# Hashed attention of an audio tower: masks in long stretches, and a block's own four tiles in two pairs

## The chip, the cores and the metric

The kernel runs on 1 core of one Trainium2 chip. The metric is the device time of one launch in microseconds (us). The time before is 5674.23 us, the median of 3 runs (5667.1 to 5680.59).

## The reference

Tokens (2 batches of 4,096) go through a linear layer, a layer norm and a GELU; then 16-head attention and a mixture of low-rank experts are added. The attention is the part that this case is about:

```
q = (x @ Wq.T + bq).reshape(B, S, H, Dh)          # Dh = 16, S = 4096
bits = (concat([q, 1]) . hyperplanes >= 0)        # 6 bits -> one of 64 buckets
scores = einsum('bhsd,bhtd->bhst', q, q) / sqrt(E)
same = (bucket[s] == bucket[t])
attn = softmax(scores * (62 + same))              # 63 inside a bucket, 62 outside
out = einsum('bhst,bhtd->bhsd', attn, v)
```

Each score is multiplied by 63 where the two tokens fall into the same bucket, else by 62.

## The kernel before

**Heads, pairs, blocks, steps.** For each of the 32 heads (batch times head) the tokens are sorted by bucket, so that equal buckets lie side by side. A loop runs over 16 pairs of heads; its body is written out for both heads. A head has 8 blocks of 512 queries, so a pair has 16 blocks, called 0 to 15 here. A block has 8 steps (0 to 7), each with four of the 32 key tiles of 128 tokens, so a pair has 128 steps. A step has two units of two tiles each: a unit is one PSUM area of 128 keys x 1,024 columns (two tiles against 512 queries). Three such areas are used in turn.

**The path of a unit.** PE multiplies keys by queries into the area (`fill`, L887; two units per step, issued two steps ahead), ACT takes the exponential into `work` (L743), and PE multiplies that by the values, four tiles at once (`values`, L898). A fill waits until ACT has read the area's last unit, three units earlier. The sums of a block are copied by DVE (`sums_copied`, L1308) in step 1 of the next block, folded by PE in the same step (L906), and divided by DVE in step 3 (`attended`, L1314, L1318).

**How the bucket factor gets in.** Tiles outside the block's own 512 tokens can share a bucket with a query only across the block's left or right edge. For these the factor comes out of the product itself: the upper 64 partitions of `keys` and `queries` carry parts masked by "is this token's bucket the one at the edge". DVE makes them for the next block during this one (class `Prep`): for seven stretches of 512 keys a mask (L1245, from the codes and two per-partition numbers) and a product (L1252), the own stretch (L1256), then masked queries (L1245, L1266) and the own queries (L1271, L1276). They are dealt over steps 0 to 6 by `pieces`. For the block's own four tiles DVE makes a 128 x 512 table of factors (`coefficient`, L1296) and multiplies the scores in PSUM by it (`own_scores`, L1304), ahead of the exponential. One own tile stands in each odd step (`key_tiles`), as the second tile of its first unit; ACT waits there for `diag_done`.

**The sort for the pair after.** In the first head of a pair DVE also does the counting for the next pair: `hot` (L1177) in the steps of block 2, `count` (a running sum, L1185 with its carry L1188) in those of block 3, `mask_counts` (L1197) in those of block 4; PE multiplies the results into ranks in steps 52 to 54 (block 6). POOL scatters and gathers rows with indirect DMAs (L636, L645).

**What sets the order.** Each engine runs its own list in the written order, and semaphores hold it back. DVE's list is written by `head_pair`: per step a table or an own product, then sums or division, then a piece of the preparation, then a piece of the sort. A DVE instruction that waits holds everything behind it. SP issues the loads of queries, keys and codes, one block ahead.

Of the kernel before, what the change touches and what calls it, by code (L numbers as in the profile page):

```python
# [22 lines left out]
BANK = 512  # L23
# [67 lines left out]
def audio_tower(nc, x_t, w_tok, gamma, beta, wq_t, bq, wv_t, bv, hyper, hyper_b, base_w_t, base_b, lora_a, lora_b,  # L91
# [12 lines left out]
    with ExitStack() as ctx:  # L104
# [262 lines left out]
        MASKS = [2 + (c > 0) + (c < CHUNKS - 1) + CHUNKS - 1 for c in range(CHUNKS)]  # L367
# [37 lines left out]
        def _(sp):  # L405
# [146 lines left out]
            load_queries(0, 0)  # L552
            with sp.Fori(0, PAIRS) as pair:
                for g in range(PAIR_CHUNKS):
                    odd, c = g // CHUNKS, g % CHUNKS
                    h = pair * 2 + odd
                    sp.wait_ge(exp_done, pair * UNITS + (g * CHUNK_UNITS + 4))
                    if c < CHUNKS - 1:
                        load_queries(odd, c + 1, (lambda: sp.wait_ge(rank_psum, pair + 1)) if g == 1 else None)
                    else:  # L560
                        load_queries(1 - odd, 0)
                        key_base(0, turned_pay[:, 1 - odd, :], key_base_in[0])
# [12 lines left out]
                    if g == 1:  # L575
                        load_codes((pair * 2 + 2) & (ALL_HEADS - 1))
# [113 lines left out]
        def _(act):  # L690
# [84 lines left out]
        def _(pe):  # L775
# [90 lines left out]
            def ranks(nth, first, last):  # L866

                if first == 0:
                    pe.wait_ge(starts_ready, nth + 1)
                    pe.wait_ge(counts_masked, nth * CHUNKS + CHUNKS)  # L870
# [107 lines left out]
        def _(dve):  # L978
# [193 lines left out]
            def hot(nth, k):  # L1172

                cols = slice(k * BANK, (k + 1) * BANK)
                if k == 0:
                    dve.wait_ge(codes_in, nth * 32 + 32)
                dve.tensor_scalar(hots[:, cols], hots[:, cols], bucket_col[:, 0:1], None, ALU.is_equal).then_inc(hot_made, 1)  # L1177

            def count(nth, k):

                cols = slice(k * BANK, (k + 1) * BANK)
                dve.wait_ge(hot_made, nth * CHUNKS + (k + 1))
# [11 lines left out]
            def mask_counts(nth, k):  # L1194
                cols = slice(k * BANK, (k + 1) * BANK)
                dve.wait_ge(counted, nth * CHUNKS + (k + 1))
# [19 lines left out]
            class Prep:  # L1216

                def __init__(self, pair, g):
# [3 lines left out]
                    self.base = MASKS_BEFORE[g]  # L1222

                def made(self, ins):
                    ins.then_inc(mask_made, 1)
                    self.n += 1
                    dve.wait_ge(mask_made, self.pair * PAIR_MASKS + (self.base + self.n))

                def begin(self, ahead):

                    if ahead is not None:
                        dve.wait_ge(exp_done, ahead)
# [9 lines left out]
                def edge(self, where, cols):  # L1242

                    m = mask[up, self.n % 2, :]
                    self.made(dve.tensor_scalar(m, codes[up, self.odd, cols], bounds[up, self.odd, where, self.c:self.c + 1], eye_sb[up, SHIFT:SHIFT + 1],  # L1245
                                                ALU.is_equal, ALU.max))
                    return m

                def other_keys(self, k):
                    cols = slice(k * BANK, (k + 1) * BANK)  # L1250
                    m = self.edge(LEFT if k < self.c else RIGHT, cols)
                    dve.tensor_tensor(keys[up, self.par, cols], m, turned_pay[up, self.odd, cols], ALU.mult)  # L1252

                def own_keys(self):
                    cols = slice(self.c * BANK, (self.c + 1) * BANK)
                    self.made(dve.tensor_scalar(keys[up, self.par, cols], codes[up, self.odd, cols], bucket_col[up, 0:1], GAIN, ALU.is_equal, ALU.mult))  # L1256

                def loaded(self):
# [4 lines left out]
                def edge_queries(self, where):  # L1263
                    m = self.edge(where, slice(self.c * BANK, (self.c + 1) * BANK))
                    to = queries[up, self.par, where, :]
                    dve.tensor_tensor(to, to, m, ALU.mult)  # L1266

                def own_queries(self):
                    cols = slice(self.c * BANK, (self.c + 1) * BANK)
                    to = queries[up, self.par, OWN, :]  # L1270
                    self.made(dve.tensor_scalar(to, codes[up, self.odd, cols], bucket_col[up, 0:1], NEAR, ALU.is_equal, ALU.subtract))  # L1271
                    nth = self.pair * CHUNKS + self.g // 2
                    dve.wait_ge(base_in[self.par], nth * 32 + 32)
                    if self.c < 2:
                        dve.wait_ge(key_base_in[self.par], (self.pair * 2 + self.odd) * 48 + 48)
                    dve.tensor_tensor(to, to, nu_b[up, self.par, :], ALU.mult).then_inc(prep_ready, 1)  # L1276
                    assert self.n == MASKS[self.c]

                def pieces(self, ahead):

                    others = [k for k in range(CHUNKS) if k != self.c]
                    edges = [w for w, there in ((LEFT, self.c > 0), (RIGHT, self.c < CHUNKS - 1)) if there]
                    yield lambda: (self.begin(ahead), self.other_keys(others[0]))
                    yield lambda: self.other_keys(others[1])
# [201 lines left out]
```

## Time and profile before

| | before |
|---|---|
| median of 3 runs | 5674.23 us |
| profiled execution | 5664.33 us |
| its span | 5662.5 us |
| mean granted TensorE clock in it | 0.933 |
| busy: PE, DVE, ACT, POOL | 89%, 75%, 71%, 40% |
| stages: input layers, attention loop, experts | slices 1 to 4, 5 to 38, the last ones |

A slice is a fortieth of the span, 141.6 us. The busy time of PE is modelled for pipelined matmuls, so a busy share says less than the distance between the starts of equal pieces of work. In the loop the fold (L906) stands once in each block at the same place, and the distance from fold to fold is the time of a block.

### The profile page before, as it was taken

Reading aid. Unit: us, or ns where it says so; the run is one execution under the profiler, and the core shown is the slowest. Engines: PE = TensorE matmul, PEld = TensorE weight load, DVE = VectorE, ACT = ScalarE, POOL = GpSimd, SP = SyncE. Lnnn points to the kernel's source line nnn. Section 1 sums busy time; section 2 is a strip of 40 time slices with the busy share of each in tenths; the row PEclk is TensorE's granted clock in tenths of the full one; section 3 lists DMA queues with packets and bytes.
Section 4 is the critical chain, followed back from the end, with each engine's and each line's share of the span. In section 5 each row is a group of like instructions: output and inputs, shape, how many; then the busy total and the mean of one; then the engine's idle time right before and its main releaser. Section 6 shows DMA issues by size and latency. Waiting matters only on the chain.

```text
span 5662.5 us, 99529 instructions
## 1 busy us (share of the span) xinstructions
PE 5012.6 (89%) x29906; PEld 1611.2 (28%) x29906; DVE 4257.2 (75%) x10040; ACT 4032.9 (71%) x4291; POOL 2277.2 (40%) x2346
## 2 busy tenths in 40 slices
PE   6772599999999999999999989898989898999599
PEld 4441122222222222222222222222222222222266
DVE  5554587878787878787888888888888888878433
ACT  2221487888888788878887878787878787878411
POOL 2210344453535353535353626253544444444211
PEclk8775799999999999999999999999999999999787
DMA  5775433333434343333343334333333333333100
GB/s 72 83 81 63 76 66 70 57 72 60 73 63 73 61 73 63 65 67 68 62 73 60 72 59 74 61 68 67 69 62 71 62 65 64 65 70 60 38 26 33
DMA packets 1020012, 366.18 MB, mean 65 GB/s; under 512 B 872487, under 2 KB 990306, under 8 KB 1008738
## 3 DMA queue, kind: packets, MB, share of 16 engines
q1 hardware_dynamic: 952900, 316.28, 33.4%
q0 software_dynamic: 66560, 43.12, 4.2%
q8 instruction: 275, 4.51, 0.4%
q14 instruction: 277, 2.27, 0.1%
HBM read 127.63 MB, written 86.52 MB: 38 GB/s over the span
## 4 chain that ended last, share of the span: by engine, by line
PE 45%; DVE 25%; issue 15%; ACT 7%; DMA 3%; SPq 3%; POOL 1%; DVEq 1%; ACTq 0%; POOLq 0%
PE psum L898 19%; PE psum L887 19%; DVE mask L1245 8%; ACT work L743 6%; DVE psum L1304 4%; DVE counts L1185 3%; DVE coeff L1296 2%; PE psum L906 2%; SPq L428 2%; DMA pay_rows<-turned_pay 2%; DVE hots L1177 1%; PE psum L968 1%; PE psum L962 1%; DMA code_rows<-keys 1%; DVE keys L1252 1%
## 5 line engine op out<-in xcount | busy, mean ns | idle before, releaser
L743 ACT ACTIVATE work<-psum 128x1024 f32<-128x1024 f32 x4096 | 3853.0, 1037 | 873.5 <-DVE psum L1304 675.5
L887 PE MATMUL psum<-queries,keys 128*128 128x512 f16 x8192 | 2265.3, 388 | 345.7 <-ACT work L743 198.2
L898 PE MATMUL psum<-work,v_op 128*32 128x512 f32 x16384 | 2221.8, 615 | 0.2 <-ACT work L743 0.2
L887 PEld LDWEIGHTS psum<-queries,keys 128*128 128x128 f16 x8192 | 609.0, 101 | 2607.0 <-ACT work L743 2126.8
L1245 DVE TENSOR_SCALAR mask<-codes,bounds,eye_sb 64x512 f16<-64x512 f16 x2248 | 982.9, 437 | 389.9 <-ACT work L743 308.1
L636 POOL DMA_INDIRECT pay_sorted<-payload,rank_put x1056 | 1046.0, 991 | 322.1 <-issue 322.1
L645 POOL DMA_INDIRECT att_tok<-att_sorted,rank_get x1024 | 1008.9, 985 | 307.3 <-issue 307.1
L1304 DVE SCALAR_TENSOR_TENSOR psum<-psum,coeff 128x512 f32<-128x512 f32 x1024 | 714.9, 698 | 171.4 <-PE psum L887 150.2
L1252 DVE TENSOR_TENSOR keys<-mask,turned_pay 64x512 f16<-64x512 f16 x1799 | 761.3, 423 | 61.3
L898 PEld LDWEIGHTS psum<-work,v_op 128*32 128x32 f32 x16384 | 325.4, 109 | 888.3 <-issue 676.2
L625 POOL TENSOR_TENSOR payload<-side_cols,one 128x64 f16<-128x64 f16 x33 | 12.1, 368 | 1402.3 <-DMA payload<-pay_rows 1273.3
L1296 DVE TENSOR_SCALAR coeff<-codes,key_code 128x512 f16<-128x512 f16 x1024 | 382.6, 374 | 47.2 <-issue 32.2
L632 POOL TENSOR_TENSOR pace<-pace 1x1 f32<-1x1 f32 x65 | 13.5, 208 | 692.6 <-DVE rank_put L1206 389.0
L906 PEld LDWEIGHTS psum<-fold,sums 128*128 128x128 f32 x2048 | 280.0, 199 | 41.3 <-issue 3.8
L906 PE MATMUL psum<-fold,sums 128*128 128x32 f32 x2048 | 259.1, 272 | 0.8 <-DVE sums L1308 0.8
L606 POOL TENSOR_TENSOR rstd<-var_e,neg_half 128x4 f32<-128x4 f32 x48 | 48.7, 1015 | 503.6 <-DVE var_e L995 503.6
L1308 DVE COPY sums<-psum 128x512 f32<-128x512 f32 x256 | 176.5, 690 | 43.2 <-PE psum L898 29.5
L1266 DVE TENSOR_TENSOR queries<-queries,mask 64x512 f16<-64x512 f16 x449 | 190.8, 425 | 15.3
L1185 DVE TENSOR_TENSOR_SCAN counts<-hots,carry,one 128x512 f16<-128x512 f16 x136 | 182.9, 1344 | 3.7
L710 ACT ACTIVATE turned_pay<-work 128x1024 f16<-128x1024 f32 x16 | 16.9, 1056 | 212.3 <-DVE work L1043 212.3
L1276 DVE TENSOR_TENSOR queries<-queries,nu_b 64x512 f16<-64x512 f16 x257 | 108.7, 423 | 14.0 <-DVE queries L1271 0.2
L799 PE MATMUL psum<-work,codes 128*128 128x512 f32 x128 | 89.6, 864 | 24.8 <-ACT work L701 24.8
(145 smaller groups left out, 2295.5 us busy)
## 6 DMA issues: line engine op xcount, KB each, us to landing
queries<-turned_pay SPq DMA_DIRECT2D x514, 96.0 KB
payload<-pay_rows SPq DMA_DIRECT2D x34, 1024.0 KB, 6.8
codes<-side_rows SPq DMA_DIRECT2D x33, 1024.0 KB, 4.7
pay_rows<-turned_pay SPq DMA_DIRECT2D x64, 512.0 KB, 11.9
hots<-code_rows SPq DMA_DIRECT2D x34, 512.0 KB
pay_sorted<-payload,rank_put POOLq DMA_INDIRECT x1056
keys<-turned_pay SPq DMA_DIRECT2D x65, 256.0 KB
keys<-turned_pay SPq DMA_DIRECT2D x130, 128.0 KB
```

The source lines that it names most:

```text
L636: pool.indirect_dma_start(pay_sorted, bass.IndirectOffsetOnAxis(rank_put[:, odd, t:t + 1], 0), payload[:, t, :].bitcast(UINT16), None).the ...
L645: pool.indirect_dma_start(att_tok[:, t, :], None, att_sorted, bass.IndirectOffsetOnAxis(rank_get[:, odd, t:t + 1], 0)).then_inc(gathered[t ...
L743: act.activation(work[:, n % P_SLOTS, half * UNIT:(half + 1) * UNIT], x_slot[SLOT_OF[u]], ACT.Exp, scale=FAR * SCORE).then_inc(exp_done, 1)
L887: mm = pe.matmul(x_slot[SLOT_OF[u]][:, j * BANK:(j + 1) * BANK], keys[:, c % 2, t * P:(t + 1) * P], queries[:, c % 2, side(c, t), :], star ...
L898: mm = pe.matmul(acc[c % 2][32 * j:32 * (j + 1), :], v_op[:, odd, t, :], work[:, n % P_SLOTS, j * BANK:(j + 1) * BANK], start=(step == 0), ...
L906: mm = pe.matmul(acc[par][:, i * 32:(i + 1) * 32], sums[:, i * P:(i + 1) * P], fold[:, :], start=True, stop=True)
L1185: dve.tensor_tensor_scan(counts[:, cols], hots[:, cols], one32[:, 0:1].broadcast_to((P, BANK)), carry[:, min(k, 1):min(k, 1) + 1], ALU.add ...
L1245: self.made(dve.tensor_scalar(m, codes[up, self.odd, cols], bounds[up, self.odd, where, self.c:self.c + 1], eye_sb[up, SHIFT:SHIFT + 1], A ...
L1252: dve.tensor_tensor(keys[up, self.par, cols], m, turned_pay[up, self.odd, cols], ALU.mult)
L1266: dve.tensor_tensor(to, to, m, ALU.mult)
L1296: dve.tensor_scalar(coeff[:, n // 2 % 2, :], codes[:, odd, c * BANK:(c + 1) * BANK], key_code[:, odd, t:t + 1], FAR, ALU.is_equal, ALU.add ...
L1304: dve.scalar_tensor_tensor(x, x, 1.0 / FAR, coeff[:, n // 2 % 2, :], ALU.mult, ALU.mult).then_inc(diag_done, 1)
```

## The change

**Own tiles.** They stand in steps 1 and 5 of a block, two as the first unit (both halves of the area). DVE makes the two halves of the factor table one after the other into one table, and multiplies 128 x 1,024 scores with one instruction; ACT waits for it twice per block, not four times.

**Masks.** The key masks are written straight into `keys`, in one or two long stretches of 4,096 columns together, at step 0. Two products of 2,048 columns with the turned payload follow at steps 2 and 4; the own stretch is overwritten at step 6. The query masks (both edges) stand at step 4, one product for both at step 5.

**Start of the preparation.** It waits for the score products that read the buffer last (`filled`), where it waited for the exponentials behind them. SP's query loads do the same.

**Sort.** `hot` and `mask_counts` work in four pieces of 1,024 columns, and the pieces of the sort are spread by three lists over blocks 0 to 5. SP loads the codes of the pair after next in block 7 (it loaded those of the next pair in block 1).

```diff
+HOTS_AT = [2, 8, 16, 24]
+COUNTS_AT = [6, 10, 14, 22, 30, 34, 38, 46]
+MASKS_AT = [18, 26, 40, 47]
...
-    at = step // 2 * 7 + step % 2 * 4
-    if step % 2:
-        return [others[at], own[step // 2], others[at + 1], others[at + 2]]
+    if step % 4 == 1:
+        at = step // 4 * 14 + 4
+        return own[step // 2:step // 2 + 2] + others[at:at + 2]
+    at = step // 4 * 14 + (4 * (step % 4) - 2 if step % 4 else 0)
...
-                    sp.wait_ge(exp_done, pair * UNITS + (g * CHUNK_UNITS + 4))
+                    sp.wait_ge(filled, pair * UNITS + (g * CHUNK_UNITS + 1))
...
-                    if g == 1:
-                        load_codes((pair * 2 + 2) & (ALL_HEADS - 1))
+                    if g == 7:
+                        load_codes((pair * 2 + 4) & (ALL_HEADS - 1))
...
-                        if n % 2 and half == 0:
-                            act.wait_ge(diag_done, pair * (STEPS // 2) + (n // 2 + 1))
+                        if n % 4 == 1 and half == 0:
+                            act.wait_ge(diag_done, pair * (STEPS // 4) + (n // 4 + 1))
...
-                def other_keys(self, k):
-                    cols = slice(k * BANK, (k + 1) * BANK)
-                    m = self.edge(LEFT if k < self.c else RIGHT, cols)
-                    dve.tensor_tensor(keys[up, self.par, cols], m, turned_pay[up, self.odd, cols], ALU.mult)
+                def key_masks(self):
+
+                    cut = self.own.stop if self.c else 0
+                    for where, cols in ((LEFT, slice(0, cut)), (RIGHT, slice(cut, SEQ))):
+                        if cols.stop > cols.start:
+                            self.keys_masked = self.in_edge(keys[up, self.par, cols], where, cols)
+
+                def key_rows(self, half):
+                    cols = slice(half * SEQ // 2, (half + 1) * SEQ // 2)
+                    self.wait(self.keys_masked)
+                    to = keys[up, self.par, cols]
+                    self.keys_made = self.mark(dve.tensor_tensor(to, to, turned_pay[up, self.odd, cols], ALU.mult))
...
-                    yield lambda: (self.begin(ahead), self.other_keys(others[0]))
-                    yield lambda: self.other_keys(others[1])
-                    yield lambda: (self.other_keys(others[2]), self.other_keys(others[3]))
-                    yield lambda: self.other_keys(others[4])
-                    yield lambda: (self.other_keys(others[5]), self.other_keys(others[6]))
-                    yield lambda: (self.own_keys(), self.loaded(), self.edge_queries(edges[0]))
-                    yield lambda: ([self.edge_queries(w) for w in edges[1:]], self.own_queries())
+                    yield lambda: (self.begin(read), self.key_masks())
                     yield lambda: None
+                    yield lambda: self.key_rows(0)
+                    yield lambda: None
+                    yield lambda: (self.query_masks(), self.key_rows(1))
+                    yield lambda: (self.edge_queries(), self.own_shift())
+                    yield lambda: (self.own_keys(), self.own_queries())
+                    yield lambda: None
...
-                x = x_slot[SLOT_OF[u]][:, BANK:]
-                dve.scalar_tensor_tensor(x, x, 1.0 / FAR, coeff[:, n // 2 % 2, :], ALU.mult, ALU.mult).then_inc(diag_done, 1)
+                x = x_slot[SLOT_OF[u]]
+                dve.scalar_tensor_tensor(x, x, 1.0 / FAR, coeff[:, :, :].rearrange("p a b -> p (a b)"), ALU.mult, ALU.mult).then_inc(diag_done, 1)
...
-                    if step % 2 == 0:
-                        coefficient(pair, n + 1)
-                    else:
+                    if n % 4 == 1:
                         own_scores(pair, n)
+                    elif n % 4 == 0 or n % 4 == 3:
+                        m = n + 1 if n % 4 == 0 else n + 2
+                        if m < STEPS:
+                            coefficient(pair, m, int(n % 4 == 0))
```

In DVE's list of before, steps 4 and 5 of block 3 read as follows: two masks with their products (L1245, L1252), a running sum with its carry (L1185, L1188), then the own product (L1304).

```order
L1245 TENSOR_SCALAR mask<-codes,bounds,eye_sb 64x512
L1227 REGISTER_ALU
L1252 TENSOR_TENSOR keys<-mask,turned_pay 64x512
L1245 TENSOR_SCALAR mask<-codes,bounds,eye_sb 64x512
L1227 REGISTER_ALU
L1252 TENSOR_TENSOR keys<-mask,turned_pay 64x512
L1182 REGISTER_ALU
L1185 SCALAR_TENSOR_TENSOR counts<-hots,carry,one 128x512
L1188 CAST carry<-counts 128x1
L1301 REGISTER_ALU
L1302 REGISTER_ALU
L1304 SCALAR_TENSOR_TENSOR psum<-psum,coeff 128x512
```

In the changed list the same place has the second factor table (L1319), the two query masks (L1255), the second long key product (L1269), then the own product (L1327), here of 1,024 columns.

```order
L1319 TENSOR_SCALAR coeff<-codes,key_code 128x512
L1255 TENSOR_SCALAR mask<-codes,bounds,eye_sb 64x512 x2
L1269 TENSOR_TENSOR keys<-keys,turned_pay 64x2048
L1324 REGISTER_ALU
L1325 REGISTER_ALU
L1327 SCALAR_TENSOR_TENSOR psum<-psum,coeff 128x1024
```

The running sum has left this place, and four short instructions on keys have become one long one.

A little further on, in steps 6 and 7 of block 3, the list of before has the last instructions of the preparation, a running sum, and the next own product.

```order
L1271 TENSOR_SCALAR queries<-codes,bucket_col 64x512
L1227 REGISTER_ALU
L1276 TENSOR_TENSOR queries<-queries,nu_b 64x512
L1182 REGISTER_ALU
L1185 SCALAR_TENSOR_TENSOR counts<-hots,carry,one 128x512
L1188 CAST carry<-counts 128x1
L1301 REGISTER_ALU
L1302 REGISTER_ALU
L1304 SCALAR_TENSOR_TENSOR psum<-psum,coeff 128x512
```

In the changed list a running sum (L1191) stands behind step 5's own product, then the two factor tables (x2), the next block's key masks in two stretches (L1255), and the own product of step 1 of block 4.

```order
L1191 SCALAR_TENSOR_TENSOR counts<-hots,carry,one 128x512
L1193 REGISTER_ALU
L1194 CAST carry<-counts 128x1
L1318 REGISTER_ALU
L1319 TENSOR_SCALAR coeff<-codes,key_code 128x512 x2
L1243 REGISTER_ALU
L1255 TENSOR_SCALAR keys<-codes,bounds,eye_sb 64x3072
L1255 TENSOR_SCALAR keys<-codes,bounds,eye_sb 64x1024
L1324 REGISTER_ALU
L1325 REGISTER_ALU
L1327 SCALAR_TENSOR_TENSOR psum<-psum,coeff 128x1024
```

Between these two own products lie four steps, and the key masks of the next block stand directly ahead of the second.

## Rows read from the trace of the kernel before

**Rows 1.** Page, parts 1 and 2: busy us by engine; DVE's tenths by slice.

```profile
PE 5012.6 (89%) x29906; PEld 1611.2 (28%) x29906; DVE 4257.2 (75%) x10040; ACT 4032.9 (71%) x4291; POOL 2277.2 (40%) x2346
...
DVE  5554587878787878787888888888888888878433
```

**Rows 2.** Page, costliest groups: busy, mean ns; idle before, and its main releaser.

```profile
L743 ACT ACTIVATE work<-psum 128x1024 f32<-128x1024 f32 x4096 | 3853.0, 1037 | 873.5 <-DVE psum L1304 675.5
```

**Rows 3.** Timeline of PE, an undisturbed block: start us, us, instruction, count.

```profile
2915.56 0.97 PE L906 MATMUL psum<-fold,sums 128*128 128x32 f32 x8
...
2916.37 0.59 PE L887 MATMUL psum<-queries,keys 128*128 128x512 f16 x2
2916.90 1.07 PE L898 MATMUL psum<-work,v_op 128*32 128x512 f32 x8
...
2918.86 1.07 PE L898 MATMUL psum<-work,v_op 128*32 128x512 f32 x8
...
2932.10 0.97 PE L906 MATMUL psum<-fold,sums 128*128 128x32 f32 x8
```

**Rows 4.** Timeline of PE, the folds (one per block) of that head pair.

```profile
2698.70 0.97 PE L906 MATMUL psum<-fold,sums 128*128 128x32 f32 x8
...
2735.11 0.97 PE L906 MATMUL psum<-fold,sums 128*128 128x32 f32 x8
...
2762.39 0.97 PE L906 MATMUL psum<-fold,sums 128*128 128x32 f32 x8
...
2796.43 0.97 PE L906 MATMUL psum<-fold,sums 128*128 128x32 f32 x8
...
2814.70 0.98 PE L906 MATMUL psum<-fold,sums 128*128 128x32 f32 x8
...
2948.63 0.97 PE L906 MATMUL psum<-fold,sums 128*128 128x32 f32 x8
```

**Rows 5.** Windows: length; busy (count) of PE, PEld, DVE, ACT, POOL; PEclk; DMA.

```profile
2146.00:2173.00 27.00, 19.76 (x103) 4.28 (x101) 24.49 (x51) 15.81 (x17) 1.19 (x1) 0.89 0.61 67
...
2241.00:2258.00 17.00, 16.99 (x107) 4.66 (x105) 14.00 (x34) 15.00 (x17) 13.04 (x14) 1.00 0.52 94
```

**Rows 6.** Timelines of PE, DVE, ACT around a product that came late.

```profile
2890.22 1.04 PE L887 MATMUL psum<-queries,keys 128*128 128x512 f16 x4
...
2894.15 0.61 PE L887 MATMUL psum<-queries,keys 128*128 128x512 f16 x2
2894.97 0.60 PE L887 MATMUL psum<-queries,keys 128*128 128x512 f16 x2 [0.21 <-ACT work L743]
...
2892.24 0.70 DVE L1304 SCALAR_TENSOR_TENSOR psum<-psum,coeff 128x512 f32<-128x512 f32 x1
...
2892.97 6.52 ACT L743 ACTIVATE work<-psum 128x1024 f32<-128x1024 f32 x7 [0.59 <-DVE psum L1304]
```

**Rows 7.** Page, costliest groups: DVE's and POOL's instructions.

```profile
L1245 DVE TENSOR_SCALAR mask<-codes,bounds,eye_sb 64x512 f16<-64x512 f16 x2248 | 982.9, 437 | 389.9 <-ACT work L743 308.1
L636 POOL DMA_INDIRECT pay_sorted<-payload,rank_put x1056 | 1046.0, 991 | 322.1 <-issue 322.1
...
L1304 DVE SCALAR_TENSOR_TENSOR psum<-psum,coeff 128x512 f32<-128x512 f32 x1024 | 714.9, 698 | 171.4 <-PE psum L887 150.2
L1252 DVE TENSOR_TENSOR keys<-mask,turned_pay 64x512 f16<-64x512 f16 x1799 | 761.3, 423 | 61.3
...
L1296 DVE TENSOR_SCALAR coeff<-codes,key_code 128x512 f16<-128x512 f16 x1024 | 382.6, 374 | 47.2 <-issue 32.2
...
L1185 DVE TENSOR_TENSOR_SCAN counts<-hots,carry,one 128x512 f16<-128x512 f16 x136 | 182.9, 1344 | 3.7
```

**Rows 8.** Groups by line, shapes apart: two longer instructions of DVE elsewhere.

```profile
L1430 DVE TENSOR_TENSOR work<-psum,hidden 128x1024 f32<-128x1024 f32 x16 | 19.6, 1225 | 24.1 <-PE psum L971 15.6 <-POOL hidden L684 8.5
...
L1106 DVE TENSOR_SCALAR work<-work 32x4096 f32<-32x4096 f32 x1 | 2.3, 2282 | 0.0
```

**Rows 9.** Line 1245 alone, a stretch with POOL busy: ns min/median/max.

```profile
L1245 DVE TENSOR_SCALAR mask<-codes,bounds,eye_sb x10: 415/417/612, 2240.7 to 2257.8; 64x512 f16<-64x512 f16 x10
```

More of the change, by code:

```diff
@@ L366, in audio_tower @@
         FIRST_LOADS, WEIGHT_LOADS = 3, 18
-        MASKS = [2 + (c > 0) + (c < CHUNKS - 1) + CHUNKS - 1 for c in range(CHUNKS)]
+        MASKS = [(c > 0) + (c < CHUNKS - 1) + 2 + (c > 0) + (c < CHUNKS - 1) + 1 for c in range(CHUNKS)]
         PAIR_MASKS = 2 * sum(MASKS)
@@ L552, in _ @@
             load_queries(0, 0)
+            sp.wait_ge(rank_psum, 1)
+            load_codes(2)
             with sp.Fori(0, PAIRS) as pair:
@@ L1222, in __init__, with mark, wait, begin @@
                     self.base = MASKS_BEFORE[g]
-                def made(self, ins):
+                    self.own = slice(self.c * BANK, (self.c + 1) * BANK)
+                    self.edges = [w for w, there in ((LEFT, self.c > 0), (RIGHT, self.c < CHUNKS - 1)) if there]
+                def mark(self, ins):
                     ins.then_inc(mask_made, 1)
                     self.n += 1
[L1227 to L1232, printed above, removed]
+                    return self.n
+                def wait(self, n):
+                    dve.wait_ge(mask_made, self.pair * PAIR_MASKS + (self.base + n))
+                def begin(self, read):
+                    if read is not None:
+                        dve.wait_ge(filled, read)
                     if self.c == 0:
@@ L1254, in own_keys, with in_edge @@
-                def own_keys(self):
-                    cols = slice(self.c * BANK, (self.c + 1) * BANK)
-                    self.made(dve.tensor_scalar(keys[up, self.par, cols], codes[up, self.odd, cols], bucket_col[up, 0:1], GAIN, ALU.is_equal, ALU.mult))
-                def loaded(self):
+                def in_edge(self, to, where, cols):
+                    return self.mark(dve.tensor_scalar(to, codes[up, self.odd, cols], bounds[up, self.odd, where, self.c:self.c + 1],
+                                                       eye_sb[up, SHIFT:SHIFT + 1], ALU.is_equal, ALU.max))
@@ L1259, in loaded, with query_masks, edge_queries @@
+                def own_keys(self):
+                    self.wait(self.keys_made)
+                    dve.tensor_scalar(keys[up, self.par, self.own], codes[up, self.odd, self.own], bucket_col[up, 0:1], GAIN, ALU.is_equal, ALU.mult)
+                def query_masks(self):
+                    for w in self.edges:
+                        self.queries_masked = self.in_edge(mask[up, w, :], w, self.own)
+                def edge_queries(self):
                     nth = self.pair * CHUNKS + self.g // 2
@@ L1261, in loaded, with own_shift @@
                     dve.wait_ge(shift_in[self.par], nth * 32 + 32)
[L1263 to L1266, printed above, removed]
+                    self.wait(self.queries_masked)
+                    both = slice(self.edges[0], self.edges[-1] + 1)
+                    to = queries[up, self.par, both, :]
+                    dve.tensor_tensor(to, to, mask[up, both, :], ALU.mult)
+                def own_shift(self):
+                    to = queries[up, self.par, OWN, :]
+                    self.shifted = self.mark(dve.tensor_scalar(to, codes[up, self.odd, self.own], bucket_col[up, 0:1], NEAR, ALU.is_equal, ALU.subtract))
                 def own_queries(self):
-                    cols = slice(self.c * BANK, (self.c + 1) * BANK)
-                    to = queries[up, self.par, OWN, :]
-                    self.made(dve.tensor_scalar(to, codes[up, self.odd, cols], bucket_col[up, 0:1], NEAR, ALU.is_equal, ALU.subtract))
                     nth = self.pair * CHUNKS + self.g // 2
@@ L1374, in head_pair @@
                             dve.memset(wait_carrier[:, :], 0.0).then_inc(acc_free, 1)
-            for k in range(CHUNKS):
-                hot(0, k)
+            for j in range(CHUNKS // 2):
+                hot(0, j)
             for k in range(CHUNKS):
@@ L1380, in _ @@
             total(0)
-            for k in range(CHUNKS):
-                mask_counts(0, k)
+            for j in range(CHUNKS // 2):
+                mask_counts(0, j)
             start_columns(0)
```

67 lines of the change are left out of this document (33 added, 34 removed).

## The prediction

> **What bounds the kernel now.** The page first: PE is busy for 89% of the span, DVE for 75%, and in the loop DVE's tenths change between 8 and 7 from slice to slice; a slice is about half a head pair, so every pair is alike, and its first head is the fuller one [rows 1]. Busy shares alone would make PE the bound. The groups say otherwise: ACT stood idle for 873.5 us ahead of its exponentials, 675.5 us of it until a product of L1304 was done [rows 2].
>
> The timeline gives the floor. In an undisturbed block the values of two neighbouring steps start 1.96 us apart (2916.90, 2918.86), and the fold delays the next fill by 0.81 us (2915.56 to 2916.37); fold to fold is 16.54 us, which is 8 x 1.966 + 0.81. Here PE waits for nobody [rows 3]. Against it I hold the folds of the whole pair. From block 1's to block 15's are 2948.63 - 2698.70 = 249.93 us for 14 blocks; at the floor they would take 231.56. One excess is PE's own: the stretch with the rank products lasts 2814.70 - 2796.43 = 18.27 us, 1.73 more. So 249.93 - 231.56 - 1.73 = 16.64 us per pair are waits, and 27.28 - 16.54 = 10.74 of them lie in one block, the one with the running sums (2735.11 to 2762.39) [rows 4]. In such a block of another pair DVE is busy for 24.49 of 27.00 us while the granted clock averages 0.89 (part of it at 1.2, the rest at 2.4 GHz); in an ordinary block DVE has 14.00 of 17.00 and the clock is 1.00 [rows 5]. DVE, in its order of instructions, is the bound in a few blocks and PE in the rest.
>
> How late may a product be? In one block an own fill ended at 2891.26 (2890.22 + 1.04). DVE began its product 0.98 later, at 2892.24, was done at 2892.94, and ACT began at 2892.97, 0.03 behind it and 1.71 behind the fill. PE's fill for the unit four further on began at 2894.97, 0.82 behind the one before it; two fills without a wait go 0.485 apart (half of 0.97). It was 0.335 late, so an exponential that begins up to 1.71 - 0.335 = 1.37 us behind the fill costs nothing [rows 6]. ACT's units follow each other by 0.91 ((6.52 - 1.04) / 6).
>
> **The change part by part.** Own product: two of 0.70 become one [rows 7]. A 128 x 1024 instruction of DVE that reads PSUM took 1.225 [rows 8]; I take 1.23, between 1.1 (the column rate alone) and 1.40 (two of today's). With DVE free, the exponential begins 0.04 + 1.23 + 0.03 = 1.30 behind the fill: 0.07 of cover in step 5. In step 1 the fold of 0.81 lies ahead of that fourth fill, so the third binds, which needs the exponential of the unit itself: limit 1.37 + 0.91 - 0.485 = 1.80, cover 0.5. So all hangs on DVE being free when the fill ends.
>
> Key masks: seven of 0.437 and seven products of 0.423 go, 6.0 us per block [rows 7]. For the masks that come the nearest row is an fp32 instruction of the same kind with 4,096 columns, 2.28 us, 0.52 ns a column beyond a fixed part of 0.15 [rows 8]. Sixteen-bit operands halve a column's cost in products with two tensors (0.423 in place of the 0.70 of 512 fp32 columns); I take the half here as well: 4096 x 0.26 = 1.07, and 0.28 fixed for each of two stretches (0.415 - 0.13), 1.6 us. The ends: 1.3 for one stretch, 3.5 for eight at today's price. A product of 2,048 columns is 0.423 + 3 x 0.25 = 1.2, at most 1.7. With the own products, DVE's work in a block sinks by 6.0 + 2.8 - 1.6 - 2.4 - 2.5 = 2.3 us.
>
> The wait for `filled`: let T be the end of step 5's own fill. The last fill of the block is five later: T + 0.485, 1.97, 3.455, 3.94, 5.42. Then the buffer is free and the masks may start.
>
> DVE's list, step 1 to step 5 (T: end of step 1's fill): product to 1.27, sums (as long as a 512-column product) to 2.0, long product to 3.25, in two blocks a running sum with carry, 1.56 with gaps, to 4.8; table 0.38 to 3.65 (5.2); the division waits for the fold (about 4.3) and ends by 5.0 (5.9); table 5.4 (6.3); two query masks 6.3 (7.2); long product 7.55 (8.45). The next own fill = 8.67. DVE is early in either case, so step 5's thin cover of 0.07 holds.
>
> Step 5 to step 1: product 1.27, edge queries 0.7 to 2.0, two short ones to 2.75, own queries to 3.2, running sum (six blocks) to 4.8, two tables to 3.95 (5.55), wait until 5.47, masks to 7.1 (7.2). Needed at 7.86 + 0.04. In three blocks 1,024 columns of `hot` follow, at most 0.97: 8.2, 0.3 late, under the cover of 0.5. No price.
>
> What moves for nothing: the sort's pieces, which lie behind own products with a microsecond to spare; SP's query loads start earlier than now; the loads of codes go from block 1 to block 7, behind query and key loads that take SP some 6 us of a block's 16.5, and are wanted two blocks later at the earliest (block 0 of the next pair is nine blocks off). SP's wait for the ranks in block 7 holds the rest of that block's query loads by about 2 us, and DVE wants those in step 5, some 10 us later; without that cover the miss is paid once per pair.
>
> A rule of the Trainium skill stands against long masks: "SBUF — State Buffer", section "Who interferes with whom", has a DVE instruction that takes both its ports and a GpSimd instruction shut each other out for the whole of the one that came first. By it, masks would stand behind POOL's indirect DMAs. The trace has that only in part: with POOL busy for 13.04 of 17.00 us [rows 5], ten masks took 0.415 to 0.612, median 0.417 [rows 9]. It is the second rival below.
>
> Sum: 16 pairs x 16.64 = 266 us. 5664.3 (the profiled execution) - 266 = 5398; the median of the runs is 9.9 above that execution, so 5408. The rest of block 15 and the first block's waits, under 0.5 us a pair, make it 5,405. The pair's turn-over, two blocks with restart, stays.
>
> **Rivals.** First, a product that outlasts its cover: DVE is free, but 1,024 columns take 1.40, and step 5 pays 0.10 in each of 256 blocks, 26 us: 5,431. If DVE also comes 0.5 late there, (0.17 + 0.5 - 0.07) x 256 = 154 in place of the 26: 5,559. For it: cover of 0.07 is next to nothing. Against: 1.225 was measured in PSUM.
>
> Second, a mask held by POOL: L636 takes 0.99 [rows 7]; masks would end at 5.47 + 0.96 + 1.6 = 8.05, 0.15 late, under the cover; in three blocks of a pair `hot` makes it 1.1 late, 0.6 above the cover: 0.6 x 3 x 16 = 29 us, 5,434. Rows 9's 0.2 speaks against so much.
>
> Third, slower than before: the 4,096-column masks run at one column a cycle, as fp32 from PSUM does (0.70 for 512, 1.03 ns a column beyond a fixed part). They take 4.2 + 2 x 0.28 = 4.8, end at 10.3, 2.4 late, 1.9 above the cover, in all 256 blocks: +486 - 266 = +220, some 5,890. It outweighs the gain from 266 / 256 = 1.04 above the cover on, a mask of 4.0 us. Against it: eight of today's masks take 3.5, and a long one should not be dearer.
>
> Fourth, the waits go and something else comes late that these rows do not show (a load, a queue, PE's clock under steadier work): half the gain, 5,540. The clock of 1.00 in a full block [rows 5] speaks against the last.
>
> **How the numbers follow.** Forecast 0.72, with its own range 5,390 to 5,430; first rival 0.13; second 0.05; third 0.04; fourth 0.06. The point is the forecast's, 5,405. Downwards the floor leaves little: 5,385, if the turn-over shrinks with it. Upwards I go into the first and second rivals, to 5,480; about 0.15 is left out. A difference of 0.2% (11 us) is what a measurement of this kernel tells from none. Faster by more: 0.93 (the first two rivals are faster too); within it 0.02; slower 0.05.
>
> **What would show it.** Right: fold to fold 16.5 to 16.7 us in blocks 1 to 5 and 8 to 14; the 1,024-column product near 1.23 us, begun within 0.1 of its fill in step 5; key masks of a block near 1.6 us in all; ACT's idle time put down to DVE below a fourth of 675.5; DVE's busy time near 3,600 us. Wrong: blocks of 17 us or more with the product late in step 5 (first rival), masks far above 1.6 us (second, third), or PE waiting for ACT where DVE was on time. If the masks take over 2.9 us, the sum fails at the step-1 cover.

## The result, and the profile after

The changed kernel takes 5396.44 us (median of 4 runs, 5393.40 to 5399.47) against 5670.66 us for the kernel before in the same comparison: a ratio of 0.9515, 95% interval 0.9498 to 0.9531. The forecast was 5,405. The profiled execution took 5395.58 us, 268.75 less than that of before.

A ledger by PE's folds says where the time went. From block 1's fold to block 15's, summed over the 16 pairs, it was 4000.7 us and is 3731.7: -269.0. The 15 turn-overs between pairs (block 15's fold to the next block 1's) went from 644.3 to 638.8: -5.5. The start up to the first fold gave 0.6; from the last fold to the end it is some 6 us longer (355.0, 361.1), which was not traced further. The turn-overs say nothing of the change: in the controls below, which differ from these two kernels in a load, they are 646.7 before and 649.4 after. The gain lies inside the pairs.

Parts 1, 2 and 4 of the page after (part 4 is the chain of work that ended last, by engine):

```profile
PE 4918.1 (91%) x29906; PEld 1622.0 (30%) x29906; DVE 3482.1 (65%) x6565; ACT 4052.2 (75%) x4291; POOL 2564.4 (48%) x2346
...
DVE  5554476767676767676767676767676767676233
...
PE 83%; DMA 4%; issue 3%; ACT 3%; SPq 3%; DVE 3%; POOL 1%; ACTq 0%; DVEq 0%; POOLq 0%
```

Against [rows 1], DVE's tenths in the loop fall from 7 and 8 to 6 and 7, and its busy time by 775 us. The chain is now PE's; before, DVE held 25% of it and PE 45%. The same line of the page before:

```profile
PE 45%; DVE 25%; issue 15%; ACT 7%; DMA 3%; SPq 3%; POOL 1%; DVEq 1%; ACTq 0%; POOLq 0%
```

PE's timeline after, the folds of one pair (blocks 1, 5, 6, 7 and 15 begin here):

```profile
2579.11 0.97 PE L912 MATMUL psum<-fold,sums 128*128 128x32 f32 x8
...
2645.25 0.97 PE L912 MATMUL psum<-fold,sums 128*128 128x32 f32 x8
...
2661.79 0.97 PE L912 MATMUL psum<-fold,sums 128*128 128x32 f32 x8
2680.06 0.97 PE L912 MATMUL psum<-fold,sums 128*128 128x32 f32 x8
...
2812.34 0.97 PE L912 MATMUL psum<-fold,sums 128*128 128x32 f32 x8
```

[Rows 4] had 249.93 us for these 14 blocks; here they take 2812.34 - 2579.11 = 233.23. The stretch with the rank products has 18.27; the other 13 take 16.53 or 16.54 each, which is the floor of [rows 3]. That holds in all 16 pairs. No wait of PE's on DVE is left there.

Windows after that are exactly one block long, one with running sums and an ordinary one (columns as in [rows 5]):

```profile
2628.72:2645.25 16.53, 16.53 (x105) 4.58 (x104) 14.41 (x25) 15.09 (x17) 0.00 (x0) 1.00 0.27 86
...
2779.27:2795.81 16.54, 16.54 (x106) 4.58 (x104) 10.95 (x19) 15.09 (x17) 7.23 (x9) 1.00 0.49 95
```

In place of 24.49 of 27 us, DVE's fullest block has 14.41 of 16.53, so two microseconds are free; PE shows no idle time, and the granted clock is 1.00 (2.4 GHz) in both.

The page's costliest groups after:

```profile
L749 ACT ACTIVATE work<-psum 128x1024 f32<-128x1024 f32 x4096 | 3872.2, 1039 | 578.3 <-DVE psum L1327 288.2
...
L651 POOL DMA_INDIRECT att_tok<-att_sorted,rank_get x1024 | 1183.1, 1155 | 307.3 <-issue 307.1
...
L1327 DVE SCALAR_TENSOR_TENSOR psum<-psum,coeff 128x1024 f32<-128x1024 f32 x512 | 631.1, 1233 | 598.8 <-PE psum L893 595.1
L1269 DVE TENSOR_TENSOR keys<-keys,turned_pay 64x2048 f16<-64x2048 f16 x514 | 629.7, 1225 | 8.0
```

The own product, 1,233 ns, now waits for PE (595.1 us). That is the turn of [rows 2, 7]: the one who is waited for has become the one who waits. The idle time of ACT that is put down to DVE is still 288.2 us; what it means is seen in the next view.

Timelines of PE, DVE and ACT after, around the own products of step 5 and of step 1:

```profile
2750.50 1.04 PE L893 MATMUL psum<-queries,keys 128*128 128x512 f16 x4
...
2758.36 1.04 PE L893 MATMUL psum<-queries,keys 128*128 128x512 f16 x4
...
2748.60 1.23 DVE L1269 TENSOR_TENSOR keys<-keys,turned_pay 64x2048 f16<-64x2048 f16 x1
2751.58 1.23 DVE L1327 SCALAR_TENSOR_TENSOR psum<-psum,coeff 128x1024 f32<-128x1024 f32 x1 [1.74 <-PE psum L893]
...
2757.05 1.55 DVE L1255 TENSOR_SCALAR keys<-codes,bounds,eye_sb 64x3072 f16<-64x3072 f16 x2 [1.99 <-PE psum L893]
2759.44 1.23 DVE L1327 SCALAR_TENSOR_TENSOR psum<-psum,coeff 128x1024 f32<-128x1024 f32 x1 [0.85 <-PE psum L893]
...
2752.84 7.44 ACT L749 ACTIVATE work<-psum 128x1024 f32<-128x1024 f32 x8 [0.68 <-DVE psum L1327]
2760.71 2.86 ACT L749 ACTIVATE work<-psum 128x1024 f32<-128x1024 f32 x3 [0.42 <-DVE psum L1327]
```

In step 5 the fill ends at 2751.54, the product begins 0.04 later, and ACT begins at 2752.84: 1.30 behind the fill. DVE had been free for 1.74 us. In step 1 the long masks end 0.85 us ahead of the product. ACT idles 0.68 + 0.42 = 1.10 us per block, 282 us over 256 blocks, nearly all of that 288; PE loses nothing by it.

Groups by line with shapes apart, after (the columns of [rows 8]): key masks and `hot`.

```profile
L1255 DVE TENSOR_SCALAR keys<-codes,bounds,eye_sb 64x4096 f16<-64x4096 f16 x65 | 88.2, 1357 | 32.0 <-PE psum L893 30.3
...
L1255 DVE TENSOR_SCALAR keys<-codes,bounds,eye_sb 64x1024 f16<-64x1024 f16 x64 | 35.3, 552 | 44.3 <-PE psum L893 44.3
...
L1183 DVE TENSOR_SCALAR hots<-hots,bucket_col 128x1024 f16<-128x1024 f16 x68 | 32.7, 485 | 2.1
```

From 1,024 to 4,096 columns a mask grows by 0.805 us: 0.26 ns a column, and 0.28 us that does not depend on them. That is the estimate of the prediction, on both terms.

### The profile page after: what moved, and what is told of

Its sections match the earlier page's. It is cut to its first block, busy times and chain, and to the rows that moved or that the text cites. A ratio compares the mean times of both kernels' runs of the same rounds, so it can differ in the third digit from the quotient of the medians.

```text
span 5393.8 us, 93719 instructions
## 1 busy us (share of the span) xinstructions
PE 4918.1 (91%) x29906; PEld 1622.0 (30%) x29906; DVE 3482.1 (65%) x6565; ACT 4052.2 (75%) x4291; POOL 2564.4 (48%) x2346
## 4 chain that ended last, share of the span: by engine, by line
PE 83%; DMA 4%; issue 3%; ACT 3%; SPq 3%; DVE 3%; POOL 1%; ACTq 0%; DVEq 0%; POOLq 0%
PE psum L904 37%; PE psum L893 36%; PE psum L912 4%; ACT work L749 2%; SPq L432 2%; DMA pay_rows<-turned_pay 2%; PE psum L974 1%; PE psum L968 1%; DMA code_rows<-keys 1%; PE psum L956 1%; SPq L433 1%; PE psum L977 1%; ACT turned_pay L718 1%; POOL pay_sorted L642 1%; POOL att_tok L651 1%
## 5 line engine op out<-in xcount | busy, mean ns | idle before, releaser
L749 ACT ACTIVATE work<-psum 128x1024 f32<-128x1024 f32 x4096 | 3872.2, 1039 | 578.3 <-DVE psum L1327 288.2
L893 PE MATMUL psum<-queries,keys 128*128 128x512 f16 x8192 | 2197.1, 384 | 169.7 <-DVE queries L1299 72.8
L651 POOL DMA_INDIRECT att_tok<-att_sorted,rank_get x1024 | 1183.1, 1155 | 307.3 <-issue 307.1
L642 POOL DMA_INDIRECT pay_sorted<-payload,rank_put x1056 | 1152.2, 1091 | 323.3 <-issue 323.3
L1327 DVE SCALAR_TENSOR_TENSOR psum<-psum,coeff 128x1024 f32<-128x1024 f32 x512 | 631.1, 1233 | 598.8 <-PE psum L893 595.1
L1269 DVE TENSOR_TENSOR keys<-keys,turned_pay 64x2048 f16<-64x2048 f16 x514 | 629.7, 1225 | 8.0
L1255 DVE TENSOR_SCALAR keys<-codes,bounds,eye_sb 64x4096 f16<-64x4096 f16 (+6 forms) x449 | 387.4, 900 | 268.3 <-PE psum L893 266.1
L1319 DVE TENSOR_SCALAR coeff<-codes,key_code 128x512 f16<-128x512 f16 x1024 | 357.1, 367 | 47.4 <-issue 35.2
L1337 DVE RECIPROCAL inv_den<-psum 128x4 f32<-128x4 f32 x256 | 46.5, 182 | 268.9 <-PE psum L912 268.9
L1255 DVE TENSOR_SCALAR mask<-codes,bounds,eye_sb 64x512 f16<-64x512 f16 x449 | 173.9, 425 | 8.5
L1191 DVE TENSOR_TENSOR_SCAN counts<-hots,carry,one 128x512 f16<-128x512 f16 x136 | 174.5, 1283 | 4.9
L1286 DVE TENSOR_TENSOR queries<-queries,mask 64x1024 f16<-64x1024 f16 (+1 forms) x257 | 164.1, 638 | 13.7 <-DMA nu_b<-side_rows 5.6
```

What stands on the lines that cost most here:

```text
L642: pool.indirect_dma_start(pay_sorted, bass.IndirectOffsetOnAxis(rank_put[:, odd, t:t + 1], 0), payload[:, t, :].bitcast(UINT16), None).the ...
L651: pool.indirect_dma_start(att_tok[:, t, :], None, att_sorted, bass.IndirectOffsetOnAxis(rank_get[:, odd, t:t + 1], 0)).then_inc(gathered[t ...
L749: act.activation(work[:, n % P_SLOTS, half * UNIT:(half + 1) * UNIT], x_slot[SLOT_OF[u]], ACT.Exp, scale=FAR * SCORE).then_inc(exp_done, 1)
L893: mm = pe.matmul(x_slot[SLOT_OF[u]][:, j * BANK:(j + 1) * BANK], keys[:, c % 2, t * P:(t + 1) * P], queries[:, c % 2, side(c, t), :], star ...
L1191: dve.tensor_tensor_scan(counts[:, cols], hots[:, cols], one32[:, 0:1].broadcast_to((P, BANK)), carry[:, min(k, 1):min(k, 1) + 1], ALU.add ...
L1255: return self.mark(dve.tensor_scalar(to, codes[up, self.odd, cols], bounds[up, self.odd, where, self.c:self.c + 1], eye_sb[up, SHIFT:SHIFT ...
```

## The experiments

Full-list theory: DVE's list between two own products is too long in many blocks of before, so masks and their early start carry the gain and each shift of DVE's work is paid beyond the covers. Its rival, burst theory: the waits come from the stacked sort alone. In the diffs `+` is the experiment; "the control" is c_after.

**Control.** c_after is the changed kernel and c_before the kernel before, with the transposing loads of the sorted payload replaced by plain ones, so that their scores are of other numbers; every kernel below shares that. The edit inside the loop:

```diff
-sp.dma_start_transpose(turned_pay[:, odd, :].bitcast(UINT16), pay_sorted)
+sp.dma_start(turned_pay[:, odd, :], filler)
```

> Control for all runs that follow: the changed kernel, with the transposing load of the sorted payload replaced by a plain load of the same size from a table of small numbers, so that the scores are of other numbers and the load is shorter; all runs share this. The load is used blocks later, so both theories expect the changed kernel's time, 5,385 to 5,410, and blocks of 16.53 us.

> The kernel before with the same replaced load. Both theories: the time before, 5,655 to 5,685.

Measured: 5396.72 us, ratio 0.9517 (0.9502 to 0.9533), blocks of 16.53 us; and 5664.03, 0.9994 (0.9985 to 1.0004). The plain loads leave the times as they were.

**The three parts, alone and together.** sort_only is before with the spread sort alone; masks_only has the new masks with the early start, on stacked sort and single own tiles; sort_stacked, masks_old (old masks and old waits) and own_single each take one part back from the control.

```diff
 sort_stacked
-HOTS_AT = [2, 8, 16, 24]
-COUNTS_AT = [6, 10, 14, 22, 30, 34, 38, 46]
-MASKS_AT = [18, 26, 40, 47]
+HOTS_AT = [16, 18, 20, 22]
+COUNTS_AT = [24, 25, 26, 27, 28, 29, 30, 31]
+MASKS_AT = [32, 34, 36, 38]
 masks_old
-    dve.wait_ge(filled, read)
+    dve.wait_ge(exp_done, ahead)
...
-    yield lambda: (self.begin(read), self.key_masks())
+    yield lambda: (self.begin(ahead), self.other_keys(others[0]))
 own_single
-    if step % 4 == 1:
+    if step % 2:
+        return [others[at], own[step // 2], others[at + 1], others[at + 2]]
```

> The kernel before with the sort spread alone (stretches of 1,024 columns, lists over blocks 0 to 5, codes loaded in block 7); masks, their start and the single own tiles as before. Full-list theory: DVE has only some 1.5 us to spare in an ordinary block of 16.5, so the 19 us of sort, 3.2 a block, turn one block of 27 us into six of about 18 to 18.5; 10 to 14 of the 16.6 us of waits per pair stay, 5,570 to 5,630. Burst theory: the waits came from the stacking of the sort in blocks 2 to 4 and go with it, 5,430 to 5,460.

> The changed masks and their start, but the sort in steps 16 to 38 (its running sums all in block 3) and single own tiles in odd steps. Full-list theory: DVE does some 12.5 us of block work and 12.4 us of running sums in block 3, so that block lasts 22 to 25 us (27.3 before) and the others 16.5 to 17; 6 to 9 us of waits per pair, 5,490 to 5,550. Burst theory: nearly nothing changes against before, 5,630 to 5,670.

> The changed kernel with the sort stacked again (steps 16 to 38, running sums in steps 24 to 31, block 3). Full-list theory: block 3 holds 12 + 12.4 us of DVE's work and lasts 24 to 25 us, blocks 2 and 4 stay at 16.5 to 17: 8 to 9 us per pair, 5,520 to 5,545. Burst theory: all but a little of the 266 us comes back, 5,620 to 5,660.

> The changed kernel with the masks and the start of the preparation of before (seven short masks and products, waiting for exponentials). Full-list theory: blocks 0 to 5 hold 14 to 15 us of block work and 3.2 of sort, over 16.5, and own products with their cover of 0.07 come late in step 5: 17.5 to 18.5 us in these six blocks, 17 in others, 8 to 14 us per pair, 5,520 to 5,620. Burst theory: the spread sort and the pairs keep the gain, 5,400 to 5,430.

> The changed kernel with single own tiles in odd steps (a 512-column product in each). List theory: DVE has 12.7 us of work in a block and up to 3.2 of sort, under 16.5, and a product of 0.70 has 0.6 us of cover in place of 0.07; but own products now also stand in steps 3 and 7, behind key masks, running sums and long products, so a few come late: 0 to 2 us per pair, 5,396 to 5,430. Rival (the pairing is what matters, since DVE and ACT meet half as often): over 5,480.

| kernel | spread sort | long masks, early start | paired own tiles | median us | ratio to before |
|---|---|---|---|---|---|
| c_before | - | - | - | 5664.03 | 0.9994 (0.9985 to 1.0004) |
| sort_only | yes | - | - | 5643.02 | 0.9957 (0.9940 to 0.9973) |
| masks_only | - | yes | - | 5467.14 | 0.9635 (0.9619 to 0.9651) |
| sort_stacked | - | yes | yes | 5485.93 | 0.9676 (0.9660 to 0.9692) |
| masks_old | yes | - | yes | 5456.43 | 0.9616 (0.9600 to 0.9632) |
| own_single | yes | yes | - | 5394.59 | 0.9504 (0.9489 to 0.9520) |
| c_after | yes | yes | yes | 5396.72 | 0.9517 (0.9502 to 0.9533) |

The parts do not add up; they stand in for each other. By the ratios (of 5,670 us), masks with their early start are worth 257 us on the spread sort with single tiles, but 56 with paired ones. The paired tiles are worth 193 us where the masks are old and nothing where they are new (on the stacked sort they even cost 23). Spreading is worth 21 us by itself, and 74 or 90 once the masks are long. own_single's "nothing" needs a look inside: from block 1's fold to block 15's its pairs take 3739.6 us against the control's 3731.7, 7.9 us of waits that all lie in block 3 of nine pairs (the last section shows what ends late there). Its turn-overs came out shorter (635.5 against 649.4), and they differ from kernel to kernel without a known cause. Burst theory is out (sort_only and masks_only), though masks_old came nearer to it than to its rival. Full-list theory is out in its sizes: all four of its forecasts missed, sort_only from above its range, masks_only, sort_stacked and masks_old from below.

Windows of sort_only, two blocks in which running sums have moved in, and of sort_stacked, the block with the stacked ones:

```profile
2692.09:2712.28 20.19, 17.23 (x105) 4.30 (x104) 17.29 (x38) 15.09 (x18) 15.62 (x16) 1.00 0.17 25
2712.28:2731.00 18.72, 17.10 (x106) 4.39 (x105) 16.18 (x37) 15.13 (x18) 9.82 (x10) 1.00 0.15 24
```

```profile
2650.02:2673.25 23.23, 19.19 (x105) 4.76 (x104) 22.54 (x36) 15.48 (x18) 1.30 (x1) 0.85 0.60 73
```

In sort_stacked one block takes 23.23 us with DVE busy for 22.54: a burst, as in [rows 5]. In sort_only it is gone, but blocks 1 to 5 now take 20.2, 19.2, 19.0, 19.1 and 18.4 (medians over the pairs), and DVE is not even full in them. Its timeline, with a row of PE's, shows one such wait:

```profile
2699.48 0.70 DVE L1315 SCALAR_TENSOR_TENSOR psum<-psum,coeff 128x512 f32<-128x512 f32 x1
...
2704.11 1.28 DVE L1196 TENSOR_TENSOR_SCAN counts<-hots,carry,one 128x512 f16<-128x512 f16 x1
...
2705.62 0.70 DVE L1315 SCALAR_TENSOR_TENSOR psum<-psum,coeff 128x512 f32<-128x512 f32 x1
2706.23 0.34 DVE L1307 TENSOR_SCALAR coeff<-codes,key_code 128x512 f16<-128x512 f16 x1
2708.32 0.44 DVE L1256 TENSOR_SCALAR mask<-codes,bounds,eye_sb 64x512 f16<-64x512 f16 x1 [1.75 <-ACT work L754]
```

```profile
2707.43 0.61 PE L898 MATMUL psum<-queries,keys 128*128 128x512 f16 x2 [1.62 <-ACT work L754]
```

From one own product to the next DVE's list took 6.14 us, with one gap of 0.22 for a result of its own. Own tiles in every odd step come 2 x 1.966 = 3.93 us apart, so the product was late and PE stood for 1.62; then DVE itself idled 1.75 at a mask that waited for exponentials. What counts is the list between two deadlines, not the block's sum. A window of masks_old, one block:

```profile
2673.96:2690.50 16.54, 16.54 (x106) 4.58 (x105) 15.44 (x36) 15.41 (x18) 0.86 (x2) 1.00 0.46 86
```

Here DVE is busy for 15.44 of 16.54 us and the block stands on the floor; a late block 3 of own_single takes 17.40 with DVE busy for 14.38. Two deadlines in a block instead of four average such a list, and so do shorter lists: that the paired tiles help only where the masks are old fits this, but no run counts deadlines by themselves.

**The early start alone.**

```diff
-    dve.wait_ge(filled, read)
+    dve.wait_ge(exp_done, read)
...
-    prep = ahead.pieces(pair * UNITS + max(g * CHUNK_UNITS, 1))
+    prep = ahead.pieces(pair * UNITS + (g * CHUNK_UNITS + 4))
```

> The changed kernel, but DVE's preparation waits for the exponentials again, not for the score products. That wait ends 1.1 to 2 us later, and the masks of 1.6 us end 0.3 to 1 us behind step 1's own fill, less 0.5 of cover. Cover theory: 0 to 0.5 us in 256 blocks, and more in the three blocks with hot behind the masks: 5,400 to 5,500. Rival (DVE has time enough, the wait's kind is without effect): 5,390 to 5,400.

Measured: 5457.69 us, 0.9619 (0.9603 to 0.9635), 58 us dearer than the control by the ratios. Of the blocks 1 to 14 few stay at 16.53; most take 16.65 or some 17.2. DVE's and PE's timelines in one of 17.23, with `hot` behind the masks:

```profile
2617.43 1.74 DVE L1261 TENSOR_SCALAR keys<-codes,bounds,eye_sb 64x2048 f16<-64x2048 f16 x2 [1.89 <-ACT work L755]
2619.20 0.49 DVE L1189 TENSOR_SCALAR hots<-hots,bucket_col 128x1024 f16<-128x1024 f16 x1
2619.60 1.23 DVE L1333 SCALAR_TENSOR_TENSOR psum<-psum,coeff 128x1024 f32<-128x1024 f32 x1
```

```profile
2617.31 1.04 PE L899 MATMUL psum<-queries,keys 128*128 128x512 f16 x4
...
2621.94 0.60 PE L899 MATMUL psum<-queries,keys 128*128 128x512 f16 x2 [0.63 <-ACT work L755]
```

The fill ended at 2618.35 and the product began 1.25 behind it, 1.21 later than in the changed kernel. Less a cover of 0.5 that is 0.7, and the block takes 17.23 in place of 16.53. The early start is thus worth on the paired tiles about what long masks and early start are worth there together (58 and 56 us). Whether short masks with the early start would reach the control was not run.

**The two covers.** A reduction of DVE is put ahead of the own product, behind its wait for the fill: 0.42 us in step 5, the same in step 1, 1.22 us in step 1.

```diff
+                if n % CHUNK_STEPS == 5:      # step1_late, step1_more: == 1
+                    dve.tensor_reduce(spare[:, 0:2], base_sb[:, :, 0:128], AX.X, ALU.max)
```

> A reduction of 256 columns, about 0.4 us, that nothing needs, on DVE between the arrival of step 5's own scores and their product, in every block. Cover theory (0.07 us in step 5): (0.43 - 0.07) x 256 blocks = 92 us, 5,470 to 5,500, blocks of 16.9. Rival (the areas and ACT's spare time take up such a delay): under 5,410.

> The reduction of 256 columns of the run before, ahead of step 1's own product instead of step 5's. Cover theory (0.5 us in step 1, since the fold of 0.81 lies ahead of the fill that waits): no price, 5,390 to 5,405. Rival (both own products are equally tight): as late in step 5, 5,450 to 5,470.

> A reduction of 1,024 columns, about 1.2 us, ahead of step 1's own product. Cover theory: (1.23 - 0.5) x 256 = 187 us, 5,560 to 5,600, less the 0.1 to 0.2 us per block that the run with 0.4 us in step 5 came out below its sum, 5,540 to 5,590. Rival (step 1 has room for more than a microsecond): under 5,480.

Measured: 5457.75 us, 0.9620 (0.9604 to 0.9636), every block but the rank one 16.83; 5398.69, 0.9513 (0.9497 to 0.9529), blocks of 16.53; 5547.74, 0.9778 (0.9762 to 0.9795), blocks of 17.15. DVE's and PE's timelines of step5_late:

```profile
2609.00 0.42 DVE L1334 TENSOR_REDUCE spare<-base_sb 128x2 f32<-128x256 f32 x1 [1.02 <-PE psum L900]
2609.34 1.22 DVE L1336 SCALAR_TENSOR_TENSOR psum<-psum,coeff 128x1024 f32<-128x1024 f32 x1
```

```profile
2609.89 1.04 PE L900 MATMUL psum<-queries,keys 128*128 128x512 f16 x4
...
2611.86 1.34 PE L900 MATMUL psum<-queries,keys 128*128 128x512 f16 x4
```

The product starts 0.34 later and a stretch of fills lasts 1.34 in place of 1.04: 0.30 paid, 0.04 covered (0.07 forecast). In step 1 a delay of 0.34 costs nothing, and one of 1.14 (the product of step1_more follows its reduction by that much) costs 17.15 - 16.53 = 0.62: a cover of 0.52 (0.5 forecast). Both covers hold. step5_late's time misses its range (5,470 to 5,500) by 12 us all the same: the range took the reduction's full length as the delay, where the product follows its start by 0.34, and the block with the ranks does not pay (inside the pairs the price is 62.1 us, 0.30 for each of 13 blocks of a pair).

**What is left: the turn-over.** The loop runs eight times over two pairs each.

```diff
-            with pe.Fori(0, PAIRS) as pair:
+            for pair in over_pairs(pe):       # on every engine
...
+            with eng.Fori(0, PAIRS // 2) as two:
+                for k in range(2):
+                    yield two * 2 + k
```

> The changed kernel with two head pairs written out in the loop's body, 8 passes in place of 16. Turn-over theory: of the some 43 us from fold to fold over a pair's turn-over 10 are the restart (PE waits 4.8 us for nothing that the trace shows, ACT 3.1 us with a table load, then PE at 1.2 GHz); eight of sixteen go, 70 to 85 us, 5,310 to 5,330. Rival (the time is that of instructions coming in, and goes with the length of the code, not with the number of passes): 5,380 to 5,420.

Measured: 5327.13 us (5316.08 to 5329.05), 0.9390 (0.9374 to 0.9405): the fastest of all, some 70 us under the changed kernel, inside the range of the turn-over theory. PE's timelines, first of the changed kernel at the end of a pass, then of two_pairs between the pairs of a pass:

```profile
2536.66 0.97 PE L912 MATMUL psum<-fold,sums 128*128 128x32 f32 x8
...
2553.09 0.60 PE L893 MATMUL psum<-queries,keys 128*128 128x512 f16 x2 [1.97 <-ACT work L749]
2558.47 1.03 PE L893 MATMUL psum<-queries,keys 128*128 128x512 f16 x2 [4.78 <-issue]
2559.43 1.94 PE L904 MATMUL psum<-work,v_op 128*32 128x512 f32 x8
```

```profile
2506.30 0.97 PE L934 MATMUL psum<-fold,sums 128*128 128x32 f32 x8
...
2523.11 0.97 PE L934 MATMUL psum<-fold,sums 128*128 128x32 f32 x8
...
2539.64 0.97 PE L934 MATMUL psum<-fold,sums 128*128 128x32 f32 x8
```

At the end of a pass PE loses 1.97 and 4.78 us and then runs part of its matmuls at half speed (1.94 us in place of 1.06; the granted clock is 0.50, 1.2 GHz, from 2556.24 to 2563.07), so that block 15's fold to the next block 1's takes 2579.11 - 2536.66 = 42.45. Inside a pass the same two blocks take 2539.64 - 2506.30 = 33.34, as in all eight cases, and the granted clock in this one is 1.00: eight times some 9 us. What PE does in the 4.78 us the trace does not show.

## Why the prediction was right

**The floor.** 16.54 us per block and 1.73 for the ranks were read from before, and the changed kernel stands on them in every pair. The waits inside the pairs summed to 269.0 us; 16 x 16.64 = 266 was worked out from the one pair shown. The point lies 8.6 us above the measured 5,396.44, and most of that is the 9.9 by which the median of before stood above its profiled execution: after, the median is 0.9 above the profiled 5,395.58, and 5,664.3 - 266 alone gives 5,398.

**The own product.** Taken at 1.23, measured at 1,233 ns; begun 0.04 behind its fill; ACT 1.30 behind the fill, as worked out. That left 0.07 of cover by the sum, 0.04 by step5_late: thin, and enough, because DVE is free 1.74 us ahead (about 1 us in a block with a running sum). The first rival's two conditions both failed.

**The masks.** 1.6 us per block were taken, 387.4 / 256 = 1.5 measured. They ended 0.8 ahead of the need in the forecast (7.1 against 7.9), 0.85 in the trace. The third rival priced fp16 masks like fp32 from PSUM; they take a quarter of that per column. `hot` costs 0.485 for 1,024 columns, half of the bound of 0.97, so even its blocks are on time. The sum left out a fourth piece behind the masks: mask_counts in step 40 (block 5), 0.69 us for 1,024 columns. There the own product still begins 0.04 behind its fill (2641.92, 2641.96), with about 0.1 us to spare on DVE.

**The mask held by POOL.** The lock that the Trainium skill describes ("SBUF — State Buffer", section "Who interferes with whom") was weighed as a delay of DVE behind POOL's indirect DMAs. DVE's masks came on time, so the second rival failed; POOL's indirect DMAs grew instead, and the blocks pay nothing for it. DVE was held all the same, by another instruction of POOL that the prediction did not weigh, and its slack took that up (last section). The rival's 8.05 should read 8.03 by its own terms, which changes nothing.

**The moved loads and sort pieces.** They were costed at nothing, and no block is longer for them: all stand on the floor.

**Where it missed.** One of the signs was ill chosen: ACT's idle time put down to DVE was to sink below a fourth of 675.5 and is 43% of it. By the prediction's own working ACT must idle: it starts 1.30 behind a fill in both steps, and 1.10 us per block is what this comes to. That idle time is not on the path. DVE's busy time is 3,482 us, not 3,600, and the sum's own 2.3 us a block would have made it 4,257 - 589 = 3,668. The masks and the two kinds of product came out as worked out ((387.4 + 629.7 + 631.1) / 256 = 6.44 us a block, 6.5 in the sum). What the sum left out sank too: `hot` from 65.4 to 32.7 us, the factor tables by 25.5 and the edge queries by 26.7; mask_counts only went from 56.9 to 46.7. And the sum said nothing on how the three parts share the gain; the theory after it, that the masks with their early start carry it, was wrong in size.

## What to carry to other kernels

Where an engine has deadlines set by another, add up its list between two deadlines, with the cover that each deadline has, rather than its busy share; then fewer deadlines, shorter work and an earlier start can stand in for each other, and the second or third of them may bring next to nothing, as the paired tiles did here. Read the floor from one undisturbed stretch of the trace: once every stretch stands on it, the next gain lies elsewhere, here in the end of the loop's pass. Idle time of an engine that is not the bound is no sign of loss, even where it is put down to the engine that was.

## What the runs showed of the hardware

POOL's indirect DMAs grew where DVE's masks and key products are long. The gather of results (`att_tok`), of before (the page; after stands above):

```profile
L645 POOL DMA_INDIRECT att_tok<-att_sorted,rank_get x1024 | 1008.9, 985 | 307.3 <-issue 307.1
```

985 ns became 1,155. Over all the kernels: 985 to 1,024 ns in the four with 512-column masks (before, c_before, sort_only, masks_old), 1,069 to 1,157 in all those with long ones; the other one (L642 after) 991 to 997, against 1,067 to 1,107. The median hardly moved (945 and 947 ns); the longest went from 1,194 to 2,182, so a part of them is held. By the rule of the Trainium skill named above either engine can hold the other. No run separates the long masks from the long key products (L1269), which came with them.

DVE is held too, by POOL's addition of the results (once per head). DVE's and POOL's timelines of own_single, block 3:

```profile
2618.84 1.36 DVE L1295 TENSOR_SCALAR queries<-codes,bucket_col 64x512 f16<-64x512 f16 x1
```

```profile
2618.26 1.79 POOL L662 TENSOR_TENSOR hidden<-hidden,att_tok 128x512 f32 x1 [4.12 <-DMA att_tok<-att_sorted,rank_get]
```

The DVE instruction has a median of 0.35 us; it began 0.58 behind POOL's, took 1.36 and ended 0.15 behind it. In nine pairs of own_single an instruction of DVE's is held in block 3 like this, by 0.93 to 1.12 us, and the block takes 17.32 to 17.50; in the other seven none is held that long and it takes 16.53 or 16.54. In the changed kernel the same addition holds an instruction of DVE's in block 3 of 15 pairs, by 0.31 to 1.00 us, and every block 3 takes 16.53: with two deadlines in a block there is room for it. That the shared port is the cause was not isolated.
